# The first feed-forward's results kept as rows by slot in DRAM and fetched per token, in a two-layer attention and mixture-of-experts kernel

### Which function is being tuned?

```python
def _L0_ffn_ref(x, Wr, W1, b1, W2, b2):
    K, CAP_FACTOR = 2, 1.25
    B, T, C = x.shape            # 8, 256, 128
    E = Wr.shape[1]              # 8
    capacity = int(T / E * CAP_FACTOR)      # 40
    probs = jax.nn.softmax(x @ Wr, axis=-1)
    topk_probs, topk_experts = jax.lax.top_k(probs, K)
    ...
    pos = jnp.take_along_axis(pos_all, e_flat[..., None], axis=-1)[..., 0]
    keep = pos < capacity
    pos_c = jnp.minimum(pos, capacity - 1)
    buf = jnp.zeros((E, B, capacity, C), dtype=x.dtype)
    buf = buf.at[e_flat, b_idx, pos_c].add(x_rep * keep[..., None].astype(x.dtype))
    h = jax.nn.relu(jnp.einsum('ebnc,ech->ebnh', buf, W1) + b1[:, None, None, :])
    y = jnp.einsum('ebnh,ehc->ebnc', h, W2) + b2[:, None, None, :]
    y_tok = y[e_flat, b_idx, pos_c]
    y_tok = y_tok * keep[..., None].astype(x.dtype) * p_flat[..., None]
    return y_tok.reshape(B, T, K, C).sum(axis=2)

xn = _layernorm(x)
x = x + _L0_attn_ref(xn, ...) + _L0_ffn_ref(xn, ...)
xn = _layernorm(x)
x = x + _L1_attn_ref(xn, ...) + _L1_ffn_ref(xn, ...)
```

### What does the change do?

Each expert's result now comes out with slots on partitions (three chunks of 128, 128 and 64 slots, hidden values as the stationary operand); VectorE adds the bias from a broadcast copy, and SP stores it as rows by slot in a DRAM tensor `yd`. VectorE works out, before the feed-forward, each token's two row numbers and its two weights (`rows0`). For each batch GpSimd issues four indirect transfers of 128 rows, at units 0, 3, 6 and 9 of the step in which the gates were transposed before; one step later VectorE adds them to x with their weights. The second building of DM, the gated matrix, its transposes, the transposes of `xd`, the matmuls back to tokens and their copies on ScalarE are gone.

```diff
-GCH = [(0, 3), (3, 3), (6, 2)]
+YCH = [(0, P), (P, P), (2 * P, NSLOT - 2 * P)]
...
+    t[:, CO_B40:CO_B40 + NT] = CAP * (np.arange(NT) // TPB) - 1
...
-            if u == 4:
-                layer1("py", e)
-                ffn0("disp", g)
-                ffn0("gm", g)
+            if u % 3 == 0:
+                ffn0("get", g, u // 3)
...
-                ffn0("gt", g, 0)
-                ffn0("gte", g, 0)
...
-                ffn0("gt", g, 1)
-                ffn0("gte", g, 1)
...
-            plan.append(("ffn",))
+            plan += [("rows",), ("ffn",)]
...
-        ys = late(0, 3 * P).rearrange("p (k c) -> p k c", k=3)
+        G = [late(512 * i, 512).rearrange("p (k q c) -> p k q c", k=2, q=TPB) for i in range(2)]
         F_H = [late(1280 * i, HC * NSLOT) for i in range(2)]
-        GT = [late(2560 + 768 * i, 768).rearrange("p (k t) -> p k t", k=3) for i in range(2)]
+        F_Y = [late(2560 + 3 * C * i, 3 * C).rearrange("p (k c) -> p k c", k=3) for i in range(2)]
         xd = late(4096, NB * NSLOT).rearrange("p (b e n) -> p b e n", b=NB, e=E0)
         DM = late(6656, TPB * NSLOT).rearrange("p (q e n) -> p q e n", q=TPB, e=E0)
-        GM = late(7296, TPB * NSLOT).rearrange("p (q e n) -> p q e n", q=TPB, e=E0)
+        b2b = late(7296, E0 * C).rearrange("p (e c) -> p e c", e=E0)
...
+        yd = dram("yd", (E0 * NSLOT, C))
...
+            def store_rows(e, i):
+                sp.wait_ge(y_ok, e + 3)
+                at = yd.rearrange("(e n) c -> e n c", e=E0)[e if isinstance(e, int) else bass.ds(e, 1)]
+                at = at if isinstance(e, int) else at.rearrange("a n c -> (a n) c")
+                sp.dma_start(at[0:2 * P].rearrange("(k p) c -> p k c", p=P), F_Y[i][:, 0:2, :]).then_inc(yd_w[i], 16)
+                sp.dma_start(at[2 * P:NSLOT], F_Y[i][0:NSLOT - 2 * P, 2, :]).then_inc(yd_w[i], 16)
             def ffn():
+                for i in range(2):
+                    sp.sem_inc(yd_w[i], 32)
                 with sp.Fori(2, E0 - 1, 2) as e0:
                     for i in range(2):
                         sp.wait_ge(y_full, e0 + (i - 1))
...
                         sp.dma_start(F_W[i][:, H0:].rearrange("p (m c) -> p m c", m=HC),
                                      w["L0_ffn_W2"][bass.ds(e0 + i, 1)].rearrange("a (m p) c -> p (a m) c", p=P))\
                           .then_inc(fw_in[i], 16)
+                        store_rows(e0 + (i - 2), i)
+                for i in range(2):
+                    store_rows(E0 - 2 + i, i)
...
+            pool.dma_start(b2b[:], w["L0_ffn_b2"].rearrange("(a e) c -> a e c", a=1).broadcast_to((P, E0, C))).then_inc(b2b_in, 16)
...
-            def gated(b):
...
+            def fetch(b, j):
+                pool.wait_ge(exp_ok, sum(1 for x in plan[:plan.index(("get", 0, b, j))] if x[0] == "exp") - 2)
+                if b == 0 and j == 0:
+                    pool.wait_ge(row_ok, 1)
+                    for i in range(2):
+                        pool.wait_ge(yd_w[i], 32 * (E0 // 2 + 1))
+                if b >= 2 and j == 0:
+                    pool.wait_ge(x2_ok, b - 1)
+                q, k = j // 2, j % 2
+                pool.indirect_dma_start(G[b % 2][:, k, q, :], None, yd, bass.IndirectOffsetOnAxis(ap=slot0[:, 2 * b + q, k:k + 1], axis=0))\
+                    .then_inc(g_in[b % 2], 16)
...
-            def copy_gt(b, k):
...
-            def copy_ys(b):
...
-            def dispatch(b, again):
-                if not again and b > 0:
+            def dispatch(b):
+                if b > 0:
                     await_full(dve, "M0", ("dsm", 0, b - 1))
-                if again:
-                    dve.wait_ge(xd_ok, NB)
-                if again and b > 0:
-                    dve.wait_ge(gm_ok, b)
                 for q in range(TPB):
...
+            def rows0():
+                dve.wait_ge(key_ok, 1)
+                dve.wait_ge(gate_ok, 1)
+                for k, o in enumerate((dlt, ex)):
+                    last = dve.tensor_tensor(o[:], oh[:, :, k, :], key[:], ALU.mult)
+                link(last)
+                for k, o in enumerate((dlt, ex)):
+                    last = dve.tensor_reduce(pos0[:, :, k], o[:], AX.X, ALU.add)
+                link(last)
+                link(dve.tensor_scalar(keep0[:], pos0[:], float(CAP), None, ALU.is_le))
+                link(dve.tensor_scalar(pos0[:], pos0[:], float(CAP), None, ALU.min))
+                link(dve.scalar_tensor_tensor(out=pos0[:], in0=tif[:], scalar=float(NSLOT), in1=pos0[:], op0=ALU.mult, op1=ALU.add))
+                link(dve.tensor_tensor(pos0[:], pos0[:], K[:, CO_B40:CO_B40 + NT, None].broadcast_to((P, NT, 2)), ALU.add))
+                dve.tensor_copy(slot0[:], pos0[:])
+                for k, o in enumerate((dlt, ex)):
+                    last = dve.tensor_tensor(o[:], oh[:, :, k, :], gate[:], ALU.mult)
+                link(last)
+                for k, o in enumerate((dlt, ex)):
+                    last = dve.tensor_reduce(w0[:, :, k], o[:], AX.X, ALU.add)
+                link(last)
+                dve.tensor_tensor(w0[:], w0[:], keep0[:], ALU.mult).then_inc(row_ok, 1)
             def combine(b):
-                s = slice(2 * b, 2 * b + 2)
-                await_full(dve, f"M{b % 2}", ("po", 1, b))
+                if b == 0:
+                    dve.wait_ge(row_ok, 1)
+                dve.wait_ge(g_in[b % 2], 64 * (b // 2 + 1))
                 dve.wait_ge(x1_ok, b + 1)
-                dve.tensor_tensor(X[:, s, :], bank[f"M{b % 2}"][:, 0:T].rearrange("q (t c) -> q t c", t=2), X[:, s, :],
-                                  ALU.add)\
-                    .then_inc(x2_ok, 1)
+                for k in range(2):
+                    for q in range(TPB):
+                        i = 2 * b + q
+                        last = dve.scalar_tensor_tensor(out=X[:, i, :], in0=G[b % 2][:, k, q, :], scalar=w0[:, i, k:k + 1],
+                                                        in1=X[:, i, :], op0=ALU.mult, op1=ALU.add)
+                    if k == 0:
+                        link(last)
+                last.then_inc(x2_ok, 1)
...
+                dve.wait_ge(b2b_in, 16)
                 with dve.Fori(0, E0 - 1, 2) as e0:
                     for i in range(2):
                         dve.wait_ge(y_full, e0 + (i + 1))
-                        dve.tensor_scalar(xd[:, :, bass.ds(e0 + i, 1), :].rearrange("c b e n -> c b (e n)"),
-                                          bank[f"M{i}"][:, 0:NSLOT].rearrange("c (b n) -> c b n", b=NB),
-                                          b2T[:, bass.ds(e0 + i, 1)], None, ALU.add).then_inc(y_ok, 1)
+                        dve.wait_ge(yd_w[i], 16 * e0 + 32)
+                        dve.tensor_tensor(F_Y[i][:, 0:2, :], bank[f"M{i}"][:, 0:2 * C].rearrange("n (k c) -> n k c", k=2),
+                                          b2b[:, bass.ds(e0 + i, 1), :].broadcast_to((P, 2, C)), ALU.add)
+                        n = NSLOT - 2 * P
+                        dve.tensor_tensor(F_Y[i][0:n, 2:3, :], bank[f"M{i}"][0:n, 2 * C:3 * C].rearrange("n (k c) -> n k c", k=1),
+                                          b2b[0:n, bass.ds(e0 + i, 1), :], ALU.add).then_inc(y_ok, 1)
...
-            def gt(b, k):
...
-            def slots_out(b):
...
-            def combine(b):
...
-                        for m in range(HC):
-                            pe.wait_ge(h_ok, HC * (e0 + i) + (m + 1))
-                            last = mm(bank[f"M{i}"][:, 0:NSLOT], F_W[i][:, H0 + P * m:H0 + P * (m + 1)],
-                                      F_H[i][:, NSLOT * m:NSLOT * (m + 1)], start=(m == 0), stop=(m == HC - 1))
+                        for j, (at, n) in enumerate(YCH):
+                            for m in range(HC):
+                                if j == 0:
+                                    pe.wait_ge(h_ok, HC * (e0 + i) + (m + 1))
+                                last = mm(bank[f"M{i}"][0:n, C * j:C * (j + 1)], F_H[i][:, NSLOT * m + at:NSLOT * m + at + n],
+                                          F_W[i][:, H0 + P * m:H0 + P * (m + 1)], start=(m == 0), stop=(m == HC - 1))
```

More of the change, by code:

```diff
@@ L55 @@
 CO_B2 = CO_B1 + E0 * HC
-CO_RW = CO_B2 + E0
+CO_RW = CO_B2
 CO_LN = CO_RW + E1
@@ L59 @@
 CO_DUMP = CO_TOK + NT
-CO_UB = CO_DUMP + NTILE
+CO_B40 = CO_DUMP + NTILE
+CO_UB = CO_B40 + NT
 NCONST = CO_UB + E1 * HC
@@ L93, in constants @@
     t[:, CO_B1:CO_B1 + E0 * HC] = w["L0_ffn_b1"].reshape(E0 * HC, P).T
-    t[:, CO_B2:CO_B2 + E0] = w["L0_ffn_b2"].T
     t[:, CO_RW:CO_RW + E1] = w["L1_ffn_router_w"].T
@@ L97, in constants @@
     t[:, CO_TOK:CO_TOK + NT] = 1 + 2 * (P * np.arange(NT)[None, :] + np.arange(P)[:, None])
-    t[:, CO_DUMP:CO_UB] = 1 + 2 * NT * P + P * np.arange(NTILE)[None, :] + np.arange(P)[:, None]
+    t[:, CO_B40:CO_B40 + NT] = CAP * (np.arange(NT) // TPB) - 1
+    t[:, CO_DUMP:CO_B40] = 1 + 2 * NT * P + P * np.arange(NTILE)[None, :] + np.arange(P)[:, None]
     for e in range(E1):
@@ L296, in bank_uses @@
         return [("M0", item)]
-    if kind == "gt":
```

(43 more changed lines are left out.)

### What does the profiler show before the change?

One profiled execution on the slowest core, in us unless ns is written; L12 is line 12 of the kernel. 1 busy time (PEld: TensorE's weight loads), 2 busy tenths in 40 slices (PEclk: granted clock), 3 DMA queues, 4 the chain that ended last, 5 costly groups with the idle time before them and its releaser, 6 DMA issues.

```text
span 497.9 us, 9940 instructions
## 1 busy us (share of the span) xinstructions
PE 437.4 (88%) x3263; PEld 307.2 (62%) x3263; DVE 321.8 (65%) x988; ACT 239.6 (48%) x565; POOL 184.8 (37%) x234
## 2 busy tenths in 40 slices
PE   1578799997999999998999997999987999999985
PEld 1454456765567566564766655566557999998642
DVE  3655770117487787886877788667565676775754
ACT  2420355444555556454554434455463555554662
POOL 6580010002153543544535342566431444545000
PEclk9999999999899999999999999999998999999989
DMA  5456072423363563632245453042242121211242
GB/s 172 123 115 167 27 189 57 123 79 114 83 188 117 144 178 93 174 113 65 84 146 179 154 151 94 30 132 75 65 119 70 54 75 55 76 50 39 75 129 66
DMA packets 55216, 52.76 MB, mean 106 GB/s; under 512 B 5312, under 2 KB 50000, under 8 KB 55168
## 3 DMA queue, kind: packets, MB, share of 16 engines
q1 hardware_dynamic: 44208, 35.12, 25.2%
q10 hardware_dynamic: 8528, 12.03, 8.0%
q0 software_dynamic: 2432, 5.01, 3.4%
HBM read 33.09 MB, written 19.04 MB: 105 GB/s over the span
## 4 chain that ended last, share of the span: by engine, by line
PE 61%; DVE 13%; DMA 9%; issue 7%; ACT 4%; POOL 3%; SPq 3%; DVEq 0%; ACTq 0%; POOLq 0%
PE ps_P L1611 7%; PE ps_N L1743 5%; PE ps_N L1544 4%; PE ps_M L1784 3%; DMA scr<-XQ 3%; PE ps_M L1753 3%; PE ps_P L1753 3%; PE ps_N L1550 3%; PE ps_N L1555 3%; DVE NM L1140 3%; PE ps_S L1743 3%; PE ps_S L1589 3%; PE ps_M L1654 3%; DMA scm<-MS 2%; PE ps_S L1575 2%
## 5 line engine op out<-in xcount | busy, mean ns | idle before, releaser
L885 ACT ACTIVATE PT<-ps_S 128x512 f32<-128x512 f32 x192 | 112.3, 591 | 82.2 <-PE ps_S L1589 42.3
L1140 DVE TENSOR_REDUCE NM<-ps_N 128x2 f32<-128x512 f32 (+1 forms) x192 | 127.1, 681 | 36.4 <-PE ps_N L1550 22.1
L737 POOL TENSOR_SCALAR_AFFINE_SELECT PT<-PT 128x512 f32<-128x512 f32 x80 | 48.9, 635 | 137.6 <-ACT PT L885 137.6
L1544 PE MATMUL ps_N<-maskb,identb 128*128 128x256 bf16 (+1 forms) x192 | 61.5, 320 | 2.8 <-DVE NM L1140 1.7
L803 POOL DMA_INDIRECT yt<-LATE,EI x39 | 38.8, 995 | 55.4 <-DVE LATE L1378 45.4
L1611 PE MATMUL ps_P<-PT,VA 128*16 128x256 f32 (+1 forms) x1024 | 55.3, 334 | 0.4 <-ACT PT L885 0.4
L1550 PE MATMUL ps_N<-NS 96*128 96x512 f32 x96 | 51.8, 543 | 0.0
L1555 PE MATMUL ps_N<-NS 96*128 96x256 f32 (+1 forms) x128 | 49.7, 429 | 0.0
L1589 PE MATMUL ps_S<-NS 100*128 100x512 f32 (+1 forms) x96 | 47.2, 495 | 1.6 <-ACT PT L885 1.6
L1611 PEld LDWEIGHTS ps_P<-PT,VA 128*16 128x16 f32 x1024 | 23.6, 97 | 36.1 <-issue 22.5
L987 ACT ACTIVATE LATE<-ps_N,ucol 128x128 f32<-128x128 f32 x104 | 29.7, 368 | 27.6 <-PE ps_N L1743 26.3
(11 more groups left out here) (197 smaller groups left out, 841.4 us busy)
## 6 DMA issues: line engine op xcount, KB each, us to landing
scr<-XQ SPq DMA_DIRECT2D x24, 256.0 KB
NS<-scr SPq DMA_DIRECT2D x64, 96.0 KB
ROT<-in_L_ffn_W SPq DMA_DIRECT2D x16, 256.0 KB, 3.1
EW<-in_moe ACTq DMA_DIRECT2D x8, 512.0 KB, 3.8
scr<-XQ SPq DMA_DIRECT2D x24, 128.0 KB
NS<-scr SPq DMA_DIRECT2D x8, 384.0 KB
TS<-scr ACTq DMA_DIRECT2D x8, 384.0 KB
TS<-scr ACTq DMA_DIRECT2D x32, 96.0 KB
```

What stands on the lines that cost most here:

```text
L737: last = pool.affine_select(out=v, in_=v, compare_op=ALU.is_ge, fill=0.0, base=0, pattern=[[0, 4], [1, P]], channel_multiplier=-1)
L885: act.activation(PT[:, n % NPT, r, :], bank[s][:], ACT.Exp, scale=SCALE).then_inc(exp_ok, 1)
L1140: dve.tensor_reduce(to, x, AX.X, ALU.max, negate=True).then_inc(nm_ok, 1)
L1544: mm(diag, identb[:], maskb[:, None, :].broadcast_to((P, many, P)), start=True, stop=False, skip_group_check=True)
```

### How fast was the old version?

| what | value |
|---|---|
| median of 3 runs | 499.23 us (499.07 to 500.07) |
| the profiled execution | 499.6 us, span 497.9 us |
| PE, PEld busy | 437.4 us (88%), 307.2 us (62%) |
| DVE, ACT, POOL busy | 321.8 us (65%), 239.6 us (48%), 184.8 us (37%) |
| 76 to 118 us | PE 40.73, DVE 8.23, ACT 21.20, POOL 1.22 us; granted clock 1.00 |
| 118 to 290 us | PE 158.64, DVE 132.20, ACT 90.69, POOL 75.86 us; granted clock 0.99 |
| chain that ended last | PE 61%, DVE 13%, DMA 9%, issue 7%, ACT 4% |

### Faster or slower?

The edit cost 1.9% of the run time.

The changed kernel takes 510.62 us (median of 10 runs, 504.71 to 516.11) where the kernel before takes 499.19 us (10 runs, 496.42 to 502.81): a ratio of 1.019 (95% interval 1.0147 to 1.0233), or about 9.5 us more. The ratios here leave out runs in a slower state of the chip, and by that they can differ from the ratio of the medians, which lie 11.4 us apart.

What follows compares the result with a forecast made beforehand. TensorE was taken to set the pace in steps 3 to 11 and the feed-forward; 499.2 - 19 (lighter steps) + 9 (product, row numbers, last stores) + 1 (GpSimd) gave about 490 us, range 483 to 499 us.

Steps and rivals of the forecast that it cites:

- four terms: Whole kernel: 19 us gained in the steps, 9 us lost around the feed-forward, 1 us lost on GpSimd, VectorE's additions about even.
- argument for the other side: Layer-0 steps held by transfers, layer-1 steps by VectorE and GpSimd: 7 us back against 10 lost, 502 us; chance of slower 0.12.
- the first step that failed: GpSimd in the steps: 32 fetch issues, 31 us in place of 10 us of gating, delay masks and norms: 1 us lost.
- GpSimd's room: Steps 3 to 11: GpSimd, busy for 75.86 of 172 us, has room for 32 fetch issues of 968 ns.
- the second step that failed: Steps 3 to 11: removing 3.1 us of TensorE rows per batch, at most 25 us in all, gains 19 us.
- the transfers of the layer-0 steps: Units 4 and 5 of steps loading layer 0: a transfer chain beside TensorE, so a third of 1.9 us counted in five steps.
- VectorE's four additions: Per batch on VectorE: adding the fetched rows costs about what the second building of DM did.
- The second product: Feed-forward: 8 records in 2.07 us become 24 of 128 columns in 3.1 us; 8 us lost at most, 6 likely.
- Row numbers and last stores: Around the feed-forward: VectorE's row numbers expose about 2 us before the first eviction, last stores add 1 us before the first fetch.

### Why was the prediction wrong?

The prediction said 490 us, a gain of 9 us; measured were about 9.5 us lost. It reasoned in four terms, and the runs, made by taking the change apart, give each its size.

**Main cause.** The change loses because its fetches and its new form of the second product cost more than the rest of it, above all TensorE's lighter steps, gives: with neither the kernel takes 0.982 of the time before (9 us gained); the new product form raises this to 0.998 (8 us); the 32 fetches raise it to 1.019 (10.6 us). Each of the three is uncertain by 2 to 3 us. The prediction's two large misses are about equal: 9.6 us too little for the fetches and 10 us too much for the gain. Its argument for the other side named both, a gain of 7 us and fetches in front of the norms, and gave 502 us.

**The fetches were priced at 1 us and cost 10.6 us: the first step that failed.** The prediction looked at GpSimd's room (busy 75.86 of 172 us) and let masks and norms come a little later, 1 us in all. Room is an average. GpSimd takes its instructions one after another, as the rows below show, and near the end of each step VectorE waits for its second norm (the reciprocal root of the second layernorm). The last of the step's four fetches, at unit 9, stands right in front of it. GpSimd's timeline at the end of one step of the changed kernel:

```profile
214.37 1.02 POOL L759 DMA_INDIRECT LATE<-yd,slot  x1 [0.17 <-ACT PT L897]
215.42 0.74 POOL L775 TENSOR_TENSOR X<-X,bob 128x256 f32<-128x256 f32 x1
216.24 0.19 POOL L782 TENSOR_SCALAR vpe<-mv 128x2 f32<-128x2 f32 x1
216.51 0.71 POOL L784 TENSOR_TENSOR rstd<-vpe,mhalf 128x2 f32<-128x2 f32 x1
217.55 1.22 POOL L745 TENSOR_SCALAR_AFFINE_SELECT PT<-PT 128x512 f32<-128x512 f32 x2 [0.33 <-ACT PT L897]
```

and VectorE's beside it:

```profile
217.32 0.18 DVE L1288 TENSOR_TENSOR dlt<-mv,rc 128x16 f32<-128x16 f32 x1 [1.14 <-POOL rstd L784]
217.53 0.17 DVE L1289 TENSOR_TENSOR ex<-ps_M,dlt 128x16 f32<-128x16 f32 x1
217.74 0.48 DVE L1292 TENSOR_TENSOR dlt<-ex,rstd 128x16 f32<-128x16 f32 x1
218.25 0.55 DVE L1293 TENSOR_TENSOR lg<-dlt,rc 128x16 f32<-128x16 f32 x1
```

The same VectorE operations in the kernel with neither fetches nor the new product:

```profile
204.19 0.17 DVE L1277 TENSOR_TENSOR dlt<-mv,rc 128x16 f32<-128x16 f32 x1 [0.40 <-POOL rstd L774]
204.40 0.17 DVE L1278 TENSOR_TENSOR ex<-ps_M,dlt 128x16 f32<-128x16 f32 x1
204.60 0.17 DVE L1281 TENSOR_TENSOR dlt<-ex,rstd 128x16 f32<-128x16 f32 x1
204.81 0.18 DVE L1282 TENSOR_TENSOR lg<-dlt,rc 128x16 f32<-128x16 f32 x1
```

With the fetch in front VectorE idles 1.14 us in place of 0.40 us, and its last two operations, now beside a GpSimd mask, take 0.48 and 0.55 us in place of 0.17 and 0.18 us. Over the steps that is 7.1 against 3.3 us of waiting and 7 x (0.216 + 0.316) = 3.7 us of longer operations. Issuing the same fetches early in the step, at units 0, 1, 3 and 4, removed both, but stretched VectorE's additions of the fetched rows from 491 to 596 ns (3.4 us over 32 of them). In sum 3.4 us came back (ratio 1.012 in place of 1.019), which points to the place as one part of the cost; the two intervals (1.0083 to 1.0161 and 1.0147 to 1.0233) still overlap a little.

The other part, about 7 us, was not isolated, and what it is stays open. Two causes stand beside each other. GpSimd's time and its clashes with VectorE are one: with each fetch replaced by a GpSimd multiplication that moves nothing the kernel still took 1.018, though that multiplication took 1217 ns in place of 994 ns and itself made VectorE's normalising operations twice as long. Crowded transfers are the other: those that the steps wait for landed after 24.4 us in place of 21.1 us, summed over five steps. Against it stands that this sum was 21.9 us in the kernel with the multiplications, at nearly the same time, and 22.5 us in a kernel with all the fetches and extra transposes.

The long operations are those with two operands in SBUF; the one just ahead of them, which reads PSUM, stayed at 0.17 us. By the Trainium skill, "SBUF — State Buffer", section "Who interferes with whom", a VectorE instruction with two SBUF inputs contends with a GpSimd instruction that reads SBUF, and a `tensor_scalar` that runs in a 2-port mode contends with GpSimd as well, the loser waiting for the whole instruction. Both traces agree: 391 and 491 ns in place of 175 ns beside a mask, and normalising operations of 706 ns in place of 340 ns where a GpSimd multiplication of 1217 ns stood beside them.

**The gain in the steps was forecast at 19 us and is 9 us: the second step that failed, mis-sized.** The prediction added the durations of the rows that go (3.1 us a batch) and took 19 of 25 us as lying on the path. First, the work was smaller. Two rows of busy time over steps 4 to 11, from the kernel before and from the kernel with neither fetches nor the new product:

```profile
core 0: us, PE busy (x) PEld busy (x) DVE busy (x) ACT busy (x) POOL busy (x), PEclk, DMA share, GB/s
127.50:288.20 160.70, 150.29 (x1255) 101.08 (x1251) 123.89 (x359) 86.74 (x192) 71.73 (x116) 1.00 0.45 133
```

```profile
125.30:281.60 156.30, 137.06 (x1090) 82.66 (x1082) 127.77 (x369) 77.78 (x160) 63.66 (x109) 0.98 0.45 138
```

TensorE's work has shrunk by 13.2 us here, in part hidden by a lower granted clock; with the row maxima of layer 0's later batches left out as well it is 133.6 us at a clock of 1.00, so 16.7 us less, where the rows add up to 25 us: they overlap with their neighbours. Second, only about half of the 16.7 us came back. Transposes put back into the changed kernel behave alike: they made TensorE 14.4 us busier and cost 1.1%, 5.6 us.

What holds the other half stays open; the runs show that several things stand close behind TensorE. The prediction saw one of them, the transfers of the layer-0 steps, and in its sum treated it as the only one. Issuing the row maxima ahead of the loads gave nothing that could be measured (1.016 against 1.019, with an interval of 0.7% to either side), and leaving layer 0's later maxima out neither (0.983 against 0.982): TensorE's wait for them went from 7.7 to 1.0 us and one for VectorE from 0.9 to 5.6 us. VectorE stands there because it is nearly as busy (15.6 of 18.7 us in such a step), and here the prediction dropped a term. It said that VectorE's four additions cost about what the second building of the 0/1 matrix did. They take 1.8 us a batch, while that building and the one addition from PSUM took 0.88 + 0.42 = 1.3 us; VectorE is busy for 127.77 us in place of 123.89 us, 3.9 us more, as the rows above show. How much of the time that costs was not tested.

**The clock, for which the prediction had no term, took some of the gain; how much is open.** Before, each of steps 4 to 10 shows a mean granted clock of 0.99 or 1.00. In the changed kernel the four windows from 133.8 to 152.6, 152.6 to 172.0, 172.0 to 194.1 and 234.0 to 256.0 us show 0.95, 0.95, 0.92 and 0.92. In the one from 172.0 to 194.1 us TensorE stood idle for 1.61 us for the row maxima, and the 16 matmuls on values right behind, which take 0.84 us elsewhere, took 1.29 us: a spell at 1.2 GHz, the lower of the two levels. My estimate from these means is at most 5.4 us for the four together, if TensorE had been the pace all along (half of 2 x (0.05 x 18.8 + 0.05 x 19.4 + 0.08 x 22.1 + 0.08 x 22.0) = 10.9 us at the lower level). What they cost was not tested, and the kernel with neither fetches nor the new product has two such steps itself.

**The second product: right, at the upper end.** Forecast were 6 us, 8 at most. Measured were 8 us (0.982 to 0.998); in the traces one expert follows the other after 5.37 us in place of 4.31 us, 8 x 1.06 = 8.5 us.

**Row numbers and last stores: forecast at 3 us, and none of it seen.** VectorE's small operations on row numbers were done at 77.5 us, and the first eviction was due at 81.26 us. Behind the feed-forward the first GpSimd mask, which follows the first fetch, starts 6.1 us after the last product in the changed kernel and in the one without fetches alike. No part of the time is theirs as far as the chain shows.

### What carries over to other kernels?

An engine's idle share says little about the price of one more instruction: look in its timeline at what stands right behind the new instruction, who waits for that, and which operations of another engine it will run beside. Where several engines and transfers run within a microsecond or two of one another in every step, work taken off the busiest one can be worth only about half of its busy time (here 9 of 16.7 us, and 5.6 of 14.4 us when work was put back), and rows overlap: their sum was 25 us. Count also what the change adds to the next engine. A change with several parts is best judged with one part taken out at a time: here a gain of 9 us lay under two costs of 8 and 10.6 us.

### What did the hardware show that I had not expected?

A GpSimd mask beside VectorE's 128x16 operations stretched them from 175 to 391 and 491 ns on average when both inputs lay in SBUF, and left the one with an input in PSUM at 175 ns. The same happened to 128x128 additions beside fetches and masks (491 to 596 ns) and to 128x128 normalising operations beside a GpSimd multiplication (340 to 706 ns). And narrow f32 matmuls cost more than their columns: by the chain of waits 24 records of 128 columns (3072 in all) took 3.02 us, 8 of 320 columns (2560 in all) 2.15 us, so 1.4 times the time for 1.2 times the columns, with three times as many weight loads.
